# Second attention: mixing the queries of groups 1 to 3 in one VectorE operation, and spreading them by GpSimd

## The chip, the cores and the metric

The kernel runs as one program on the 8 cores of one Trainium2 chip. Each of four batches has two cores, and each core computes two of the four tiles of 128 query tokens of its batch. The cores exchange nothing. The metric is device time in microseconds of the slowest core.

## The reference

A decoder of two layers, each of self-attention, cross-attention and a mixture of experts, all with residual additions and a layer norm ahead. The change lies in the self-attention of the second layer, with D = 128 and 16 heads of 8 columns:

```python
def _L1_attn_ref(x, w_qkv, w_out, b_out):
    D_MODEL, N_HEADS = 128, 16
    B, T, D = x.shape
    h = N_HEADS
    Hd = D // h
    qkv = jnp.einsum('btd,de->bte', x, w_qkv).reshape(B, T, 3, h, Hd)
    q = jnp.transpose(qkv[:, :, 0], (0, 2, 1, 3))
    k = jnp.transpose(qkv[:, :, 1], (0, 2, 1, 3))
    v = jnp.transpose(qkv[:, :, 2], (0, 2, 1, 3))
    logits = jnp.einsum('bhqd,bhkd->bhqk', q, k) / jnp.sqrt(Hd)
    logits = logits + (1.0 - jnp.tril(jnp.ones((T, T))))[None, None] * -10000000000.0
    attn = jax.nn.softmax(logits, axis=-1)
    out = jnp.einsum('bhqk,bhkd->bhqd', attn, v)
    out = jnp.transpose(out, (0, 2, 1, 3)).reshape(B, T, D)
    return jnp.einsum('btd,de->bte', out, w_out) + b_out

# in reference(): x is (4, 512, 128)
x = x + _L1_attn_ref(_layernorm(x, axis=-1), L1_attn_w_qkv, L1_attn_w_out, L1_attn_b_out)
```

## The kernel before

The program is six stages one after the other, one for each sub-layer; `stage_attention_1` (L1682) is the fourth. In a stage each engine has its own instruction stream, written out by hand, and waits on semaphores of the others; an engine takes its instructions strictly in the order written.

**Heads and groups.** The 16 heads are taken in four groups g of four. For a group, TensorE multiplies zqT (the normed query tokens, transposed) by a stacked weight into bank TB (`prepare(g, 0)`, L1923), so that head j of the group has its query columns in partitions 32j to 32j + 31, four copies of 8 columns each. ScalarE rounds this to `qhi` in the type fp32r (L1852), and VectorE's `prepare_q` (L1786 to L1794) forms, for each head j, either the rounded value or the remainder left by rounding, chosen by partition through the column `sel[0]`: `ps - sel * qhi` in one operation (L1791). The result goes to `qz[r][j]` with r = g % 2, a tile of 128 partitions that GpSimd has set to zero (`clear_queries`, L1755), and of which only the 32 partitions of head j are written. So one head's score is a product over all 128 partitions, in which the three other heads meet zeros. The keys of a group are made likewise, without padding, by `prepare(g, 1)` (L1920), ScalarE's `khi` (L1856) and VectorE's `prepare_k` into `ks[r]` (L1798). Queries and keys of groups 1 to 3 share bank TB: the key product of a group waits, through the semaphore qk_ready, until VectorE has read the query product.

**The loop over heads.** Scores run two heads ahead (AHEAD = 2). TensorE writes a head's two score tiles (L1932), VectorE adds the mask and takes the row's extreme (L1807), ScalarE takes the exponential into `prob` (L1864), TensorE transposes `prob` in two parts (L1947), ScalarE copies the first part (L1871) and VectorE the second (`evacuate`, L1821, tile a_pt) to SBUF. TensorE's second part of the next head waits for VectorE's copy of this one (pt_v). After each four heads TensorE multiplies by the values (L1961) and turns the result back to token order (L1973).

**The order around the change.** On VectorE, `prepare_q` of group 0 stands ahead of the loop, that of group 1 behind the scores of heads 0 and 1, and those of groups 2 and 3 in the iterations h = 3 and h = 7, two of the four operations ahead of `evacuate(h)` and two behind. `prepare_k` of groups 1, 2, 3 stands in h = 1, 5, 9. On TensorE the key products of groups 1, 2, 3 are at the end of h = 0, 4, 8, behind the transposes, and the first scores of these groups come in h = 2, 6, 10; `score` waits there for qk_ready.

**GpSimd** clears the eight `qz` tiles and `vpad`, makes `kb1` for the next stage, and then splits the dense weights of the last stage into two fp32r parts: `DenseWeights.split` (L191), two instructions for each of eight experts (L196 a cast, L198 a subtraction that waits for the cast). Its next instruction after that is the layer norm's power in the next stage (L312).

Of the kernel before, what the change touches and what calls it, by code (L numbers as in the profile page):

```python
# [8 lines left out]
ALU = mybir.AluOpType  # L9
ACT = mybir.ActivationFunctionType  # L10
AX = mybir.AxisListType.X
F32 = mybir.dt.float32
F32R = mybir.dt.float32r
# [3 lines left out]
P = 128  # L17
# [7 lines left out]
SQ = NQ * P  # L25
# [143 lines left out]
class DenseWeights:  # L169
# [18 lines left out]
        for n in range(self.LOADS):  # L188
            sp.wait_ge(self.loaded[n], 16)

    def split(self, pool, done):  # L191

        for n in range(self.LOADS):
            pool.wait_ge(self.loaded[n], 16)
            for e in range(n * self.PER_LOAD, (n + 1) * self.PER_LOAD):
                pool.tensor_copy(self.high[:, e, :], self.raw[:, e, 0:self.UP]).then_inc(done, 1)  # L196
                pool.wait_ge(done, 2 * e + 1)
                pool.tensor_tensor(self.low[:, e, :], self.raw[:, e, 0:self.UP], self.high[:, e, :].bitcast(F32), ALU.subtract).then_inc(done, 1)  # L198
# [110 lines left out]
def layernorm_pool(k, pool, tiles=NT):  # L309

    pool.wait_ge(k.var_ready, k.n_ln + 1)
    pool.tensor_tensor(k.rstd[:, 0:tiles], k.ve[:, 0:tiles], k.mhalf[:, 0:tiles], ALU.pow).then_inc(k.rstd_ready, 1)  # L312
# [1369 lines left out]
def stage_attention_1(k):  # L1682
# [12 lines left out]
    SB, PB, OB, TB = 0, 3, 6, 7  # L1695
# [3 lines left out]
    sel, mask, pick, wstack = k.constants1.sel, k.constants1.mask, k.constants1.pick, k.constants1.wstack  # L1699

    with ExitStack() as ctx:
        def sb(name, shape, dt=F32):
            return k.sb(ctx, "a1_" + name, shape, dt)
# [3 lines left out]
        qhi, khi = sb("qhi", [P, SQ], F32R), sb("khi", [P, S], F32R)  # L1707
        qz = [[sb(f"qz{r}{j}", [P, SQ], F32R) for j in range(4)] for r in range(2)]
# [9 lines left out]
        early = sb("early", [P, 1])  # L1718
        names = ("vpad_set q_zero picked zq_picked zTr zqTr zT_out zqT_out q_done k_done qhi_ready khi_ready qk_ready v_done "
                 "v_out score tile_scored exp_done ptr pt_a pt_v pv o_out turned o_scaled oscTr osc_out y_done "  # L1720
                 "ctx_keys ctx_keys_out dense_split")
        s = {n: k.sem("a1_" + n) for n in names.split()}
        ps = k.ps

# [11 lines left out]
        def with_queries(h):  # L1736

            g = h // 4 + 2
            return g if h % 4 == 3 and g < G else None
# [6 lines left out]
        with nc.Block(no_gpsimd_drain=True) as block:  # L1746
            @block.sync
            def _(sp):
                k.dense.load(k, sp)

            @block.gpsimd
            def _(pool):
                def clear_queries(r):
                    for j in range(4):
                        pool.memset(qz[r][j][:].bitcast(F32), 0.0).then_inc(s["q_zero"], 1)  # L1755

                clear_queries(0)
                layernorm_pool(k, pool)

                pool.wait_ge(s["zq_picked"], 2)  # L1760
                clear_queries(1)
                pool.memset(vpad[:].rearrange("p t h e -> p (t h e)"), 1.0).then_inc(s["vpad_set"], 1)

                pool.wait_ge(s["ctx_keys_out"], 1)
                local_mask = k.cross[1].local_mask
                pool.tensor_tensor(k.kb1[:], k.kT1[:].unsqueeze(1).to_broadcast([P, H1 // 2, KC]),
                                   local_mask[:].unsqueeze(2).to_broadcast([P, H1 // 2, KC]), ALU.mult).then_inc(k.keys_ready, 1)
                k.dense.split(pool, s["dense_split"])

            @block.vector  # L1770
            def _(v):
                layernorm_vector(k, v, k.x)

                step = inverted = chain(v, s["picked"])
                for src, dst in ((k.z, k.zq), (k.x, k.xq)):
                    for i, (even, odd) in enumerate((FIRST, SECOND)):
                        last = v.tensor_scalar(dst[:, i, :], src[:, even, :], pick[:, i, 0:1], None, ALU.mult)
                    step(last)
                    for i, (even, odd) in enumerate((FIRST, SECOND)):
                        last = v.scalar_tensor_tensor(dst[:, i, :], src[:, odd, :], pick[:, i, 1:2], dst[:, i, :], ALU.mult, ALU.add)  # L1780
                    if src is k.z:
                        last.then_inc(s["zq_picked"], 1)
                step(last)
                v.tensor_tensor(k.xq[:], k.xq[:], k.bo1[:].unsqueeze(1).to_broadcast([P, NQ, P]), ALU.add).then_inc(s["zq_picked"], 1)

                def prepare_q(g, j):  # L1786
                    r, rows = g % 2, slice(32 * j, 32 * j + 32)
                    if j == 0:
                        v.wait_ge(s["q_zero"], 4 if g == 0 else 8)
                        v.wait_ge(s["qhi_ready"], g + 1)  # L1790
                    last = v.scalar_tensor_tensor(qz[r][j][rows, :], qhi[rows, :].bitcast(F32), sel[0][rows, 0:1],  # L1791
                                                  ps[rows, TB, 0:SQ], ALU.mult, ALU.add)
                    if j == 3:
                        last.then_inc(s["qk_ready"], 1)  # L1794

                def prepare_k(g):
                    v.wait_ge(s["khi_ready"], g + 1)
                    v.scalar_tensor_tensor(ks[g % 2][:], khi[:].bitcast(F32), sel[1][:, 0:1], k.bank(key_bank(g)), ALU.mult,  # L1798
                                           ALU.add).then_inc(s["qk_ready"], 1)

                def score(h, i):
                    u = h * NQ + i
                    v.wait_ge(s["score"], u + 1)
                    if u >= 4:

                        v.wait_ge(s["exp_done"], u - 3)
                    v.tensor_tensor_reduce(sc[u % 4][:, 0:KEYS[i]], ps[:, SB + u % SCORES, 0:KEYS[i]],  # L1807
                                           mask[:, i, 0:KEYS[i]], -1.0, 3.0e38, ALU.add, ALU.min,
                                           nmax[:, h % RPROB, i:i + 1]).then_inc(s["tile_scored"], 1)

                def scale_values(g):
                    v.wait_ge(s["turned"], g + 1)
                    inverted(v.reciprocal(rsum[:, g, :, :], by_token()[:, :, :, HD1]))
                    v.tensor_tensor(osc[:, :, 4 * g:4 * g + 4, :], by_token()[:, :, :, 0:HD1],
                                    rsum[:, g, :, :].unsqueeze(3).to_broadcast([P, NQ, 4, HD1]), ALU.mult).then_inc(s["o_scaled"], 1)

                def evacuate(h):
                    v.wait_ge(s["ptr"], 2 * h + 2)
                    if h >= 8:
                        v.wait_ge(s["pv"], h // 4 - 1)  # L1820
                    v.tensor_copy(pt[h // 4 % 2][h % 4][:, EVAC[0]:], transposed_bank(h, 1)).then_inc(s["pt_v"], 1)  # L1821

                prepare_k(0)
                for j in range(4):
                    prepare_q(0, j)
                for h in range(AHEAD):
                    for i in range(NQ):
                        score(h, i)
                for j in range(4):
                    prepare_q(1, j)  # L1830
                for h in range(H1):
                    for i in range(NQ):
                        if h + AHEAD < H1:
                            score(h + AHEAD, i)
                        if i == 0 and with_keys(h - 1):
                            prepare_k(with_keys(h - 1))
                    for j in range(4):
                        if j == 2:
                            evacuate(h)
                        if with_queries(h):  # L1840
                            prepare_q(with_queries(h), j)
                    if h % 4 == 2 and h > 2:
                        scale_values(h // 4 - 1)
                scale_values(G - 1)
                v.wait_ge(s["y_done"], 1)
                v.tensor_tensor(k.xq[:], k.xq[:], ps[:, SB + 1, 0:SQ].rearrange("p (t n) -> p t n", n=P), ALU.add)
# [66 lines left out]
            def _(pe):  # L1913
# [12 lines left out]
                def score(h, i):  # L1926
                    r, j, u = h // 4 % 2, h % 4, h * NQ + i
                    if i == 0 and j == 0:
                        pe.wait_ge(s["qk_ready"], 2 * (h // 4) + 2)
                    if u >= SCORES:  # L1930
                        pe.wait_ge(s["tile_scored"], u - SCORES + 1)
                    pe.matmul(ps[:, SB + u % SCORES, 0:KEYS[i]], qz[r][j][:, i * P:(i + 1) * P], ks[r][:, 0:KEYS[i]],  # L1932
                              start=True, stop=True).then_inc(s["score"], 1)
# [398 lines left out]
```

## Time and profile before

| | us |
|---|---|
| median of 3 runs | 407.1 |
| the three runs | 405.54, 407.1, 430.28 |
| the profiled execution | 404.67 |
| its span, first to last instruction, slowest core (core 7) | 402.3 |
| spans of the eight cores | 396.3 to 402.3 |
| the second attention on core 7 | about 289 to 345 |

The profiled execution's time is 2.4 us more than its span: what lies around the instructions. All times of rows are counted from the start of the span of their core. An idle time in brackets is that of the engine ahead of the instruction, with the instruction that ended it. PEld is the loading of weights, which goes beside PE. A matmul in fp32 shows as two instructions. The ends of matmuls are modelled.

### The profile page before, as it was taken

The numbers are of one execution on the slowest core, as the hardware profiler recorded it, in microseconds if no ns is written. First come the engines' busy times: TensorE is split into PE (matmuls) and PEld (weight loads), VectorE is DVE, ScalarE is ACT, GpSimd is POOL, SyncE is SP. The second block draws the span as 40 slices with busy tenths as digits, with TensorE's granted clock in tenths as the row PEclk, the third lists the DMA queues.
The fourth block names the chain that finished last, engine by engine and source line by source line (L and its number), as shares of the span: only waits on it lengthen the run. The fifth ranks groups of instructions, "written<-read, shape, count | busy, mean of one in ns | idle before, by whom it ended". The sixth has DMA issues, their size and how long they took to land. (4 is left out here: it accounts for less than half of the span.)

```text
span 402.3 us, 6706 instructions; the slowest of 8 cores (396.3 to 402.3 us)
## 1 busy us (share of the span) xinstructions
PE 359.9 (89%) x2138; PEld 244.4 (61%) x2138; DVE 272.8 (68%) x706; ACT 261.4 (65%) x561; POOL 226.2 (56%) x279
## 2 busy tenths in 40 slices
PE   8987889999897978999999999999877878898895
PEld 3765556665683635767777777765355555464684
DVE  4886687778318657589776666686379685454995
ACT  3896777787213717998898898774248676271762
POOL 4401988865306861589998888879279100500353
PEclk9996999999999989999999999999889899598999
DMA  7720000000000031623323312110360000000000
GB/s 165 132 70 2 1 2 0 2 2 0 2 1 2 2 80 30 169 67 103 104 69 90 104 57 75 54 52 2 95 218 1 2 1 2 2 1 2 0 2 13
DMA packets 28498, 17.86 MB, mean 44 GB/s; under 512 B 3560, under 2 KB 27568, under 8 KB 28464
## 3 DMA queue, kind: packets, MB, share of 16 engines
q1 hardware_dynamic: 28464, 17.44, 16.1%
q8 instruction: 17, 0.28, 0.3%
q14 instruction: 17, 0.14, 0.1%
HBM read 17.30 MB, written 0.13 MB: 43 GB/s over the span
## 5 line engine op out<-in xcount | busy, mean ns | idle before, releaser
L1604 ACT ACTIVATE f_act_h<-ps 128x512 f32<-128x512 f32 x80 | 47.2, 599 | 12.8 <-PE ps L256 10.6
L1620 DVE TENSOR_TENSOR f_hid<-f_act_h,ps 128x512 f32<-128x512 f32 x80 | 50.6, 676 | 4.0 <-PE ps L1499 4.0
L1467 POOL TENSOR_TENSOR f_hl<-f_hid,f_hh 128x512 fp32r<-128x512 f32 x39 | 50.8, 1307 | 2.6 <-ACT f_hh L1576 2.6
L1624 DVE TENSOR_TENSOR f_hl<-f_hid,f_hh 128x512 fp32r<-128x512 f32 x34 | 33.0, 969 | 26.7 <-ACT f_hh L1576 26.2
L1576 ACT ACTIVATE f_hh<-f_hid 128x512 fp32r<-128x512 f32 x73 | 45.9, 630 | 6.0 <-DVE f_hid L1620 6.0
L498 POOL TENSOR_SCALAR a_prob<-a_prob,a_rsum 128x130 f32<-128x130 f32 (+3 forms) x64 | 35.9, 577 | 18.2 <-DVE a_rsum L736 18.2
L1459 POOL TENSOR_TENSOR f_gl<-f_raw_g,f_gh 128x512 fp32r<-128x512 f32 x20 | 30.2, 1510 | 17.1 <-ACT f_gh L1560 17.1
L612 ACT ACTIVATE a_prob<-a_sc,a_nmax 128x130 f32<-128x130 f32 (+3 forms) x64 | 35.3, 554 | 7.0 <-DVE a_nmax L729 6.8
L729 DVE CUSTOM_DVE_ANT_0 a_sc<-ps,a_bias 128x130 f32<-128x130 f32 (+3 forms) x64 | 28.2, 486 | 10.3 <-PE ps L851 6.4
L312 POOL TENSOR_TENSOR ln_rstd<-ln_var_eps,mhalf 128x4 f32<-128x4 f32 (+1 forms) x6 | 5.5, 920 | 49.2 <-DVE ln_var_eps L293 48.3
L254 PE MATMUL ps<-f_hh,f_dh 128*128 128x512 f32 x73 | 32.7, 448 | 0.0
L254 PE MATMUL ps<-f_xh,f_gh 128*128 128x512 f32 x80 | 32.4, 405 | 0.2 <-POOL f_gl L1459 0.2
L1463 POOL TENSOR_TENSOR f_dl<-f_raw_d,f_dh 128x512 fp32r<-128x512 f32 x20 | 28.0, 1398 | 7.1 <-ACT f_dh L1567 7.1
L255 PE MATMUL ps<-f_xh,f_gl 128*128 128x512 f32 x80 | 31.7, 396 | 0.0
L256 PE MATMUL ps<-f_xl,f_gh 128*128 128x512 f32 x80 | 31.6, 395 | 0.0
L743 DVE COPY a_pt<-ps 128x384 f32<-128x384 f32 (+1 forms) x40 | 22.2, 576 | 13.3 <-PE ps L860 13.3
L262 PE MATMUL ps<-nothing 128*128 128x512 bf16 x84 | 26.7, 478 | 2.7 <-PEq L1024 1.4
L256 PE MATMUL ps<-f_hl,f_dh 128*128 128x512 f32 x73 | 28.8, 395 | 0.0
L255 PE MATMUL ps<-f_hh,f_dl 128*128 128x512 f32 x73 | 28.6, 391 | 0.0
L860 PE MATMUL ps<-ident,a_prob 128*128 128x128 f32 x160 | 23.0, 281 | 3.8 <-POOL a_prob L498 2.3
L851 PE MATMUL ps<-a_kT,a_qT 64*128 64x130 f32 (+4 forms) x160 | 25.0, 438 | 0.6 <-DVE a_nmax L729 0.6
L860 PEld LDWEIGHTS ps<-ident,a_prob 128*128 128x128 f32 x160 | 17.2, 141 | 13.1 <-issue 6.3
(354 smaller groups left out, 888.8 us busy)
## 6 DMA issues: line engine op xcount, KB each, us to landing
f_raw_g<-in_expert_gates SPq DMA_DIRECT2D x20, 256.0 KB, 3.4
f_raw_d<-in_expert_downs SPq DMA_DIRECT2D x20, 256.0 KB, 3.1
f_dense<-in_dense_pairs SPq DMA_DIRECT2D x4, 768.0 KB, 7.3
a_qn<-in_L_attn_w_q SPq DMA_DIRECT2D x1, 512.0 KB, 5.3
a_kn<-in_L_attn_w_kv SPq DMA_DIRECT2D x1, 512.0 KB, 8.0
a_vv<-in_L_attn_w_kv SPq DMA_DIRECT2D x1, 512.0 KB, 8.9
a_wo<-in_L_attn_w_out SPq DMA_DIRECT2D x1, 512.0 KB, 5.6
x_resid<-in_x SPq DMA_DIRECT2D x1, 256.0 KB, 2.7
```

The costliest lines, as they stand in the source:

```text
L254: pe.matmul(out, lh, rh, start=start, stop=False, skip_group_check=skip)
L255: pe.matmul(out, ll, rh, start=False, stop=False, skip_group_check=skip)
L256: return pe.matmul(out, lh, rl, start=False, stop=stop, skip_group_check=skip)
L498: last = pool.tensor_scalar(prob[:, g % 2, e, i, 0:keys(i)], prob[:, g % 2, e, i, 0:keys(i)], rsum[:, g % 2, e, i:i + 1], 0.0, ALU.mult, A ...
L612: act.activation(prob[:, g % 2, e, i, 0:keys(i)], sc[e][i][:], ACT.Exp, scale=-1.0, bias=nmax[:, g % 2, e, i:i + 1], accum_out=sums[:, g % ...
L860: last = pe.transpose(ps[:, bank, at:at + P], prob[:, h // 2 % 2, h % 2, i, NULLS + kt * P:NULLS + (kt + 1) * P], k.ident[:])
L1459: pool.tensor_tensor(gl[g % WR][:], raw_g[g % WR][:], gh[g % WR][:].bitcast(F32), ALU.subtract).then_inc(s["gl_out"], 1)
L1467: pool.tensor_tensor(hl[w % R][:], hid[w % R][:], hh[w % R][:].bitcast(F32), ALU.subtract).then_inc(s["hl_odd"], 1)
L1576: act.activation(hh[w % R][:], hid[w % R][:], ACT.Copy).then_inc(s["hh_done"], 1)
L1604: act.activation(act_h[w % RA][:], k.bank(HB[w % len(HB)]), ACT.Silu).then_inc(s["act_done"], 1)
L1620: v.tensor_tensor(hid[w % R][:], act_h[w % RA][:], k.bank(CB[w % len(CB)]), ALU.mult).then_inc(s["hid_done"], 1)
L1624: v.tensor_tensor(hl[w % R][:], hid[w % R][:], hh[w % R][:].bitcast(F32), ALU.subtract).then_inc(s["hl_even"], 1)
```

## The change

For groups 1 to 3, `mix_queries` makes one operation on 128 partitions and 256 columns into a new tile `qmix[g % 2]`. GpSimd then copies each head's 32 partitions to `qz[g % 2][j]`, each copy waiting for the one before (`spread_queries`). TensorE's first score of a group waits for the four copies (q_spread). GpSimd's split of the dense weights is cut in two halves of four experts: spread 1, experts 0 to 3, spread 2, experts 4 to 7, spread 3. On VectorE the mixing of groups 2 and 3 stands whole ahead of `evacuate(h)`. Group 0 stays with `prepare_q`.

```diff
@@ DenseWeights
-    def split(self, pool, done):
-        for n in range(self.LOADS):
+    def split(self, pool, done, first, end):
+        for n in range(first, end):
             pool.wait_ge(self.loaded[n], 16)
             for e in range(n * self.PER_LOAD, (n + 1) * self.PER_LOAD):
                 pool.tensor_copy(self.high[:, e, :], self.raw[:, e, 0:self.UP]).then_inc(done, 1)
@@ stage_attention_1
+        qmix = [sb(f"qmix{r}", [P, SQ], F32R) for r in range(2)]
@@ gpsimd
-                k.dense.split(pool, s["dense_split"])
+                def spread_queries(g):
+                    if g == 1:
+                        pool.wait_ge(k.keys_ready, 1)
+                    else:
+                        pool.wait_ge(s["dense_split"], 8 * (g - 1))
+                    pool.wait_ge(s["qk_ready"], 2 * g + 1)
+                    for j in range(4):
+                        rows = slice(32 * j, 32 * j + 32)
+                        if j:
+                            pool.wait_ge(s["q_spread"], 4 * (g - 1) + j)
+                        pool.tensor_copy(qz[g % 2][j][rows, :], qmix[g % 2][rows, :]).then_inc(s["q_spread"], 1)
+                    pool.wait_ge(s["q_spread"], 4 * g)
+
+                spread_queries(1)
+                k.dense.split(pool, s["dense_split"], 0, 2)
+                spread_queries(2)
+                k.dense.split(pool, s["dense_split"], 2, 4)
+                spread_queries(3)
@@ vector
                 def prepare_q(g, j):
                     r, rows = g % 2, slice(32 * j, 32 * j + 32)
                     if j == 0:
-                        v.wait_ge(s["q_zero"], 4 if g == 0 else 8)
+                        v.wait_ge(s["q_zero"], 4)
                         v.wait_ge(s["qhi_ready"], g + 1)
                     last = v.scalar_tensor_tensor(qz[r][j][rows, :], qhi[rows, :].bitcast(F32), sel[0][rows, 0:1],
                                                   ps[rows, TB, 0:SQ], ALU.mult, ALU.add)
                     if j == 3:
                         last.then_inc(s["qk_ready"], 1)
+
+                def mix_queries(g):
+                    v.wait_ge(s["qhi_ready"], g + 1)
+                    if g == 3:
+                        v.wait_ge(s["q_spread"], 4)
+                    v.scalar_tensor_tensor(qmix[g % 2][:], qhi[:].bitcast(F32), sel[0][:, 0:1], ps[:, TB, 0:SQ], ALU.mult,
+                                           ALU.add).then_inc(s["qk_ready"], 1)
...
-                for j in range(4):
-                    prepare_q(1, j)
+                mix_queries(1)
                 for h in range(H1):
                     for i in range(NQ):
                         if h + AHEAD < H1:
                             score(h + AHEAD, i)
                         if i == 0 and with_keys(h - 1):
                             prepare_k(with_keys(h - 1))
-                    for j in range(4):
-                        if j == 2:
-                            evacuate(h)
-                        if with_queries(h):
-                            prepare_q(with_queries(h), j)
+                    if with_queries(h):
+                        mix_queries(with_queries(h))
+                    evacuate(h)
@@ tensor, score(h, i)
                     if i == 0 and j == 0:
                         pe.wait_ge(s["qk_ready"], 2 * (h // 4) + 2)
+                        if h:
+                            pe.wait_ge(s["q_spread"], 4 * (h // 4))
```

## Rows read from the trace of the kernel before

**Rows 1.** Windows, second attention: busy us (instructions) by engine, clock, DMA

```profile
294.00:345.00 51.00, 38.74 (x296) 26.85 (x297) 34.72 (x112) 32.23 (x63) 18.63 (x22) 0.92 0.08 26
```

**Rows 2.** Waits from 295 to 345 us: total us, times, longest us

```profile
PE ps L1947 <- DVE a_pt L1821: 2.3, 3, 1.1
...
PE ps L1920 <- DVE a_qz L1791: 2.0, 3, 0.8
```

**Rows 3.** Timeline of VectorE: start, us, line, operation, tiles, [idle, releaser]

```profile
295.77 0.75 DVE L1798 SCALAR_TENSOR_TENSOR a_ks<-a_khi,a_sel,ps 128x512 fp32r<-128x512 f32 x1 [1.66 <-ACT a_khi L1856]
296.43 1.95 DVE L1791 SCALAR_TENSOR_TENSOR a_qz<-a_qhi,a_sel,ps 32x256 fp32r<-32x256 f32 x4
...
301.53 1.95 DVE L1791 SCALAR_TENSOR_TENSOR a_qz<-a_qhi,a_sel,ps 32x256 fp32r<-32x256 f32 x4 [0.65 <-ACT a_qhi L1852]
...
309.90 0.95 DVE L1791 SCALAR_TENSOR_TENSOR a_qz<-a_qhi,a_sel,ps 32x256 fp32r<-32x256 f32 x2
310.87 0.42 DVE L1821 COPY a_pt<-ps 128x256 f32<-128x256 f32 x1
311.32 0.98 DVE L1791 SCALAR_TENSOR_TENSOR a_qz<-a_qhi,a_sel,ps 32x256 fp32r<-32x256 f32 x2
```

**Rows 4.** Timeline of TensorE's matmuls, core 7

```profile
303.53 1.12 PE L1920 MATMUL ps<-a_zT,a_wstackk 128*128 128x512 f32 x2 [0.84 <-DVE a_qz L1791]
...
306.63 0.39 PE L1932 MATMUL ps<-a_ks,a_qz 128*128 128x256 f32 x1 [0.96 <-DVE a_ks L1798]
...
311.35 0.44 PE L1947 MATMUL ps<-ident,a_prob 128*128 128x128 f32 x2 [0.91 <-DVE a_pt L1821]
312.36 1.90 PE L1920 MATMUL ps<-a_zT,a_wstackk 128*128 128x512 f32 x2 [0.57 <-DVE a_qz L1791]
...
317.52 0.39 PE L1932 MATMUL ps<-a_ks,a_qz 128*128 128x256 f32 x1
...
324.96 1.13 PE L1920 MATMUL ps<-a_zT,a_wstackk 128*128 128x512 f32 x2 [0.58 <-DVE a_qz L1791]
...
328.47 0.39 PE L1932 MATMUL ps<-a_ks,a_qz 128*128 128x256 f32 x1
```

**Rows 5.** Timeline of ScalarE

```profile
303.98 1.34 ACT L1864 ACTIVATE a_prob<-a_sc,a_nmax 128x256 f32<-128x256 f32 x2 [1.06 <-DVE a_nmax L1807]
```

**Rows 6.** Groups of VectorE by shape: count, busy us, mean ns, idle before

```profile
L1791 DVE SCALAR_TENSOR_TENSOR a_qz<-a_qhi,a_sel,ps 32x256 fp32r<-32x256 f32 x16 | 7.6, 477 | 0.9 <-ACT a_qhi L1852 0.7
...
L1798 DVE SCALAR_TENSOR_TENSOR a_ks<-a_khi,a_sel,ps 128x512 fp32r<-128x512 f32 x4 | 3.0, 748 | 2.8 <-ACT a_khi L1856 2.8
...
L1780 DVE SCALAR_TENSOR_TENSOR ln_out_query<-ln_out,a_pick,ln_out_query 128x128 f32<-128x128 f32 x2 | 0.6, 347 | 0.0
```

**Rows 7.** Groups of GpSimd by shape

```profile
L2092 POOL TENSOR_TENSOR f_hidw<-f_hid,f_ce 128x256 f32<-128x256 f32 x16 | 12.0, 760 | 18.0 <-ACT f_ce L2173 13.8 <-DVE f_hid L2215 3.5 <-PE ps L2148 0.7
...
L196 POOL CAST f_wh<-f_dense 128x512 fp32r<-128x512 f32 x8 | 4.9, 609 | 0.0
...
L330 POOL CAST ident_bf<-ident 128x128 bf16<-128x128 f32 x1 | 0.3, 290 | 0.1
```

**Rows 8.** Timeline of GpSimd

```profile
298.11 0.61 POOL L196 CAST f_wh<-f_dense 128x512 fp32r<-128x512 f32 x1
298.80 1.28 POOL L198 TENSOR_TENSOR f_wl<-f_dense,f_wh 128x512 fp32r<-128x512 f32 x1
...
305.75 0.61 POOL L196 CAST f_wh<-f_dense 128x512 fp32r<-128x512 f32 x1
```

**Rows 9.** Timelines of TensorE, key products: core 4, group 1; core 1, group 2

```profile
303.23 2.08 PE L1920 MATMUL ps<-a_zT,a_wstackk 128*128 128x512 f32 x2 [0.36 <-DVE a_qz L1791]
...
312.48 1.13 PE L1920 MATMUL ps<-a_zT,a_wstackk 128*128 128x512 f32 x2 [0.58 <-DVE a_qz L1791]
```

**Rows 10.** Windows of core 7 and of core 1; PEclk: last but two

```profile
314.00:316.00 2.00, 2.00 (x9) 1.54 (x7) 1.37 (x4) 1.37 (x4) 0.00 (x0) 0.50 0.04 8
...
310.00:316.00 6.00, 4.53 (x50) 2.72 (x47) 5.31 (x16) 4.41 (x9) 3.38 (x4) 1.00 0.02 4
```

More of the change, by code:

```diff
@@ L1720, in stage_attention_1 @@
                  "v_out score tile_scored exp_done ptr pt_a pt_v pv o_out turned o_scaled oscTr osc_out y_done "
-                 "ctx_keys ctx_keys_out dense_split")
+                 "ctx_keys ctx_keys_out dense_split q_spread")
+        qmix = [sb(f"qmix{r}", [P, SQ], F32R) for r in range(2)]
         s = {n: k.sem("a1_" + n) for n in names.split()}
```

## The prediction

> **What bounds the kernel now.** I read the page first: over the whole span TensorE is the busiest engine and VectorE the next. That is a mean over six stages, so the second view is the table of windows for the second attention alone, 294 to 345 us: TensorE 38.7 of 51 us, VectorE 34.7, GpSimd 18.6 [rows 1]. No engine is full. The stage is a relay between TensorE, VectorE and ScalarE, and what counts is which wait ends last. The third view, the waits of this stretch, shows two entries that belong to this change: TensorE's transposes of probabilities (L1947) wait for VectorE's copy a_pt (L1821), 2.3 us in 3 waits, and the key product of the next group (L1920) waits for VectorE's a_qz (L1791), 2.0 us in 3 waits [rows 2]. Fourth, the timelines of the three engines around these waits, for each of the groups 1 to 3. Their readings follow with the steps.
>
> The chain of waits on the page ends in the last stage and says nothing of this one. But the stages follow one another, the weights of the last one are in SBUF long before, and nothing after the stage waits for a DMA, so I let a gain at its end pass on whole.
>
> **What goes: twelve VectorE instructions become three.** `prepare_q` is four instructions on 32 partitions, 477 ns each, started one behind the other: 1.95 us a group [rows 3, 6]. The new `mix_queries` has the same form on 128 partitions. No row has exactly that, but L1798 is the same operation on 128 partitions and 512 columns, 748 ns [rows 6]. L1780, the same on 128 columns, takes 347 ns [rows 6]; 401 ns for 384 columns more makes 0.48 us at 256, the price of the 32-partition one, so partitions seem to cost nothing. I take 0.48 us; bounds are 0.42, the 128x256 copy of L1821 [rows 3], and 0.75, L1798 itself. VectorE saves 1.95 - 0.48 = 1.47 us a group, 4.4 us in all (3.6 with 0.75). That is the ceiling.
>
> One place where a rule would change the sum: a_ks takes 0.75 us, yet the next instruction starts 0.66 behind it, an overlap of 0.09, while four a_qz take 1.95, so no overlap [rows 3]. The Trainium skill ("VectorE: DVE Perf Modes", section "Two Vector instructions with no wait between them") says that an instruction whose operands begin in another group of 32 partitions than those before it is held until they have finished. By that rule the new instruction, which begins at partition 0, also gives back that 0.09 us, 0.3 us over three groups, and the gain below would be 3.1 in place of 2.8.
>
> **What of it lies on the path.** *Group 1.* The mixing runs from 301.53 to 303.48 [rows 3]. Behind it stands the next head's score, then ScalarE's exp, which starts at 303.98 after 1.06 us of idling [rows 5], then ScalarE's copy of the keys, then a_ks, then TensorE's first score of group 1 at 306.63 [rows 4]. TensorE's key product stands idle 0.84 us as well [rows 4]. With the mixing done at 302.01 the exp is limited by ScalarE's own earlier copy, so it moves by its whole idle time, 1.06 us, and the score comes at about 305.57. But this is core 7. On core 4 the key product waits only 0.36 us and then takes 2.08 us where core 7 needs 1.12 [rows 4, 9], as at half speed; its end, not the exp, releases ScalarE, and only 0.36 us can be gained. The cores end close together, so I take the middle, 0.7 us.
>
> *Group 2.* VectorE does two of the four at 309.90, the copy of head 3 at 310.87, the other two at 311.32 [rows 3]. TensorE waits 0.91 us for the copy, transposes for 0.44 from 311.35, then waits 0.57 us for the mixing and starts the key product at 312.36 [rows 4]. After the change: mixing to 310.38, copy from there, so 0.49 earlier; the transposes from 310.86 to 311.30, and the key product at once, since the mixing is long done. Gain 312.36 - 311.30 = 1.06 us. The two waits add up to 1.48; 0.42 of that stays, as the mixing still stands ahead of the copy. *Group 3* repeats the pattern (waits of 1.1 and 0.58 us [rows 2, 4]): 1.03 us.
>
> Sum: 0.7 + 1.06 + 1.03 = 2.8 us.
>
> **What is added: twelve GpSimd copies and two waits.** The trace has no 32x256 copy on GpSimd. The nearest rows are CAST 128x512 at 609 ns and CAST 128x128 at 290 [rows 7], 0.83 ns a column, so 0.40 us for 256 columns if 32 partitions cost as much as 128. Each copy waits for the one before; the dense split shows 0.08 us between an instruction and one that waits for it [rows 8]. Four copies: 1.9 us. Bounds for one copy: 0.29 and 0.76, a two-input 128x256 operation [rows 7].
>
> They must be hidden, and three things hide them. *Spread 1* starts at 302.1 (GpSimd now waits there, with the dense split queued behind) and ends at 304.0; TensorE wants it at 305.57. *Spread 2* stands behind four experts of the split, 7.64 us in the trace [rows 8], so 304.0 + 7.7 = 311.7, and ends at 313.6. TensorE wants it at its score of group 2: 317.52 before [rows 4], less 1.06 and 1.06, so 315.4. *Spread 3*: four more experts to 321.3, the copies to 323.2; wanted at 328.47 [rows 4] less 3.2, so 325.3. Slack is 1.6, 1.8 and 2.1 us: cost zero. Without that cover each would cost up to 1.9 us.
>
> The dense split ends at about 321 in place of 313.5. Its result is for the last stage, and GpSimd has nothing behind it in the stage: cost zero. The lost wait for q_zero 8 and the new wait of the third mixing for spread 1 find their condition long met. The bank that the mixing reads is freed by qk_ready as before, only sooner.
>
> **The forecast.** The profiled execution took 404.67 us, so its own sum is 401.9. The runs shown stand at 405.54 and 407.1, 0.9 and 2.4 above it. I set the forecast against the middle of these three: 405.5 - 2.8 = 402.7 us.
>
> **The rivals.**
>
> *Late spread, ending slower.* The place is spread 3 at the first score of group 3. If four copies with their waits take c, spread 3 ends at 302.1 + 15.4 + 3c (two halves of the split lie in it) and is late by 3c - 7.8 us, so from c = 2.6, a copy of 0.57 us; spread 2 is late from c = 2.8, by less. At 0.76 a copy c is 3.4 and the delay 2.3 us: a gain of 0.5 is left. All 2.8 us are gone at c = 3.5, 0.80 us a copy, and above that the kernel is slower: at 1.28 us, the two-input split of an expert [rows 8], c is 5.4 and the delay 8.5 us, so 405.5 + 5.7 = 411. Against it: both one-input casts, of half and of twice this width, give 0.61 at most. 10%.
>
> *TensorE keeps its clock.* On core 7 the granted clock falls to 0.50, 1.2 GHz, at 314 to 316, right after the two waits of group 2, and from the key product to the first score of the next group it is 5.16 us where group 3 takes 3.51 [rows 4, 10]: 1.65 us. With shorter waits that stretch may stay at 2.4 GHz, which gives 402.7 - 1.65 = 401.0 (spreads 2 and 3 are then nearly due: slack 0.1 and 0.5 us). On core 1 the key product waits as long, 0.58 us, and the clock stays at 1.00 [rows 9, 10], so these gaps alone do not decide it. The Trainium skill ("TensorE: Matmul & The Clock Gate", section "HAM oscillation") has idle gaps of TensorE throttle the clock, and by that rule shorter waits are worth more than themselves. 15%.
>
> *Absorbed.* VectorE is earlier, but ScalarE or a half-clock TensorE ends last in each group, as on core 4 in group 1; only 0.36 a group comes through: 405.5 - 1.1 = 404.4. For it: ScalarE is as busy as VectorE in the stage, 32.2 against 34.7 us [rows 1]. Against it: in groups 2 and 3 VectorE's a_qz is what TensorE waits for. 15%.
>
> **Chances and range.** The forecast has 60%, its own range being 401 to 404. The range reaches down to 404.67 less the ceiling of 4.4, 400.2, which takes in the clock, and up to the absorbed case on the higher timed run with some late spread, 406.7. Two per cent, about what a measurement of this kernel can tell from no change, is 8 us, more than the ceiling: faster by over that 3% (clock changes in later stages on top), slower 3% (copies over 1.4 us), the same 94%.
>
> **What would show it.** Mixing: three 128x256 rows near 0.48 us. Copies: twelve rows near 0.40, the last step ending by 323. TensorE's waits for VectorE's queries ahead of the key products gone, those for a_pt near 0.4 us, and no wait of L1932 for GpSimd. The last VectorE instruction of the stage about 2.8 us nearer to its first. Copies over 0.6 us, or TensorE waiting for them, would show the forecast wrong; so would new half-clock stretches in the stage.

## The result and the profile after

The changed kernel took 400.16 us (median of four runs, 399.57 to 402.28) against 406.75 of the kernel before on the same chip: a ratio of 0.9862, 95% interval 0.9821 to 0.9904, or 5.6 us (3.9 to 7.3) where 2.8 were forecast. One of the four runs before, 430.28 us, fell into a slower state of the chip and stays out of the ratio. The gain is under the two per cent that the prediction took as its mark, as it had expected with 94%; the interval shows that there is a gain. The profiled execution took 399.57 us, its slowest core again core 7, with a span of 397.6 us (before 402.3). The window of the stage on core 7 answers to [rows 1], though it takes in 1.1 us more of the stage's beginning. Over the whole stage, from its first statistics instruction to that of the next, VectorE's busy time fell from 39.4 to 34.9 us and GpSimd's rose from 20.7 to 25.5:

```profile
294.00:341.00 47.00, 38.39 (x301) 27.15 (x299) 31.63 (x108) 32.13 (x65) 23.46 (x34) 0.93 0.16 52
```

Groups by shape, VectorE and GpSimd, for [rows 6] and [rows 7]. The mixing costs what a 32-partition operation cost, 478 ns; a copy costs 392:

```profile
L1821 DVE SCALAR_TENSOR_TENSOR a_qmix<-a_qhi,a_sel,ps 128x256 fp32r<-128x256 f32 x3 | 1.4, 478 | 0.1
...
L1781 POOL CAST a_qz<-a_qmix 32x256 fp32r<-32x256 f32 x12 | 4.7, 392 | 3.0 <-DVE a_qmix L1821 2.3
```

Timeline of VectorE on core 7 around the mixings of groups 1 and 2 ([rows 3]). The next instruction starts 0.39 to 0.40 us behind each mixing, an overlap of some 0.09:

```profile
300.94 0.48 DVE L1821 SCALAR_TENSOR_TENSOR a_qmix<-a_qhi,a_sel,ps 128x256 fp32r<-128x256 f32 x1
301.34 0.42 DVE L1835 CUSTOM_DVE_ANT_0 a_sc<-ps,a_mask 128x256 f32<-128x256 f32 x1
...
309.03 0.48 DVE L1821 SCALAR_TENSOR_TENSOR a_qmix<-a_qhi,a_sel,ps 128x256 fp32r<-128x256 f32 x1
309.42 0.42 DVE L1849 COPY a_pt<-ps 128x256 f32<-128x256 f32 x1
309.76 0.41 DVE L1835 CUSTOM_DVE_ANT_0 a_sc<-ps,a_mask 128x256 f32<-128x256 f32 x1
```

TensorE on core 7 ([rows 4]): the wait for the copy is 0.32 us in place of 0.91, and the key product follows with no wait:

```profile
309.89 0.44 PE L1974 MATMUL ps<-ident,a_prob 128*128 128x128 f32 x2 [0.32 <-DVE a_pt L1849]
310.17 1.02 PE L1945 MATMUL ps<-a_zT,a_wstackk 128*128 128x512 f32 x2
...
313.57 0.39 PE L1959 MATMUL ps<-a_ks,a_qz 128*128 128x256 f32 x1
```

GpSimd on core 7: the three spreads of 1.76 us each, and its next instruction, in the next stage, 18.9 us behind:

```profile
301.56 1.76 POOL L1781 CAST a_qz<-a_qmix 32x256 fp32r<-32x256 f32 x4 [2.28 <-DVE a_qmix L1821]
...
311.15 1.76 POOL L1781 CAST a_qz<-a_qmix 32x256 fp32r<-32x256 f32 x4
...
320.73 1.76 POOL L1781 CAST a_qz<-a_qmix 32x256 fp32r<-32x256 f32 x4
341.38 0.70 POOL L312 TENSOR_TENSOR ln_rstd<-ln_var_eps,mhalf 128x2 f32<-128x2 f32 x1 [18.89 <-DVE ln_var_eps L293]
```

**Where the time went.** The time of the slowest core mixes this stage with later ones, so from here the measure is the stage itself: from its first statistics instruction on VectorE (L284) to that of the next stage, mean over eight cores. It fell from 55.68 to 51.24 us, 4.4 us. The interval of 3.9 to 7.3 takes this in; where the rest of the 5.6 comes from is not shown. In the profiled executions the later stages took 56.6 us before and 55.6 after on average, with 10.3 and 8.2 us at half clock; half-clock time here is twice the length of a window times one minus its mean granted clock, which the view prints with two decimals, so it is good to about half a microsecond over a stage. In a second profile of the changed kernel they took 56.4.

The stage can be cut at the four key operands a_ks, so that a_ks 0 to 1 is the stretch of group 1, and so on. Its half-clock time differs from core to core, so the middle columns take the cores that ran the stretch at full clock:

| kernel | a_ks 0 to 1 | 1 to 2 | 2 to 3 | stage, mean of 8 | half clock, mean |
|---|---|---|---|---|---|
| before | - | 8.82 | 11.58 | 55.68 | 8.7 |
| changed | - | 7.38 | 9.86 | 51.24 | 6.8 |
| order only | 9.58 | 8.82 | 11.58 | 55.38 | 6.1 |
| mixing four times | - | 8.28 | 11.04 | 53.46 | 5.0 |
| group 1 alone | 8.18 | 8.82 | 11.59 | 54.21 | 6.0 |
| split late | - | 8.82 | 11.58 | 55.71 | 8.8 |
| copies twice | 8.18 | 7.4 to 7.6 | 14.7 | 55.38 | 10.5 |
| copy first | 8.19 | 7.39 | 9.86 | 50.93 | 5.4 |
| head by head | 7.94 | 7.39 | 9.86 | 49.84 | 1.8 |
| both of these | 7.94 | 7.39 | 9.86 | 50.20 | 3.3 |
| changed, again | 8.18 | 7.38 | 9.86 | 50.48 | 3.6 |
| changed, filled | 8.18 | 7.38 | 9.86 | 49.60 | 0.3 |
| before, filled | 9.58 | 8.82 | 11.57 | 55.17 | 4.0 |
| head by head, again | 7.94 | 7.38 | 9.86 | 50.29 | 3.7 |

In the row of the copies done twice, 2 to 3 is the mean of the eight cores, as each of them had half-clock time there. A row is one profiled execution.

### The profile page after: what moved, and what is told of

Read it like the earlier page. It is cut to its first block and busy times, and to the rows that moved or that the text cites. A ratio compares the mean times of both kernels' runs of the same rounds, so it can differ in the third digit from the quotient of the medians.

```text
span 397.6 us, 6713 instructions; the slowest of 8 cores (394.0 to 397.6 us)
## 1 busy us (share of the span) xinstructions
PE 360.2 (91%) x2138; PEld 245.1 (62%) x2138; DVE 268.3 (67%) x697; ACT 261.3 (66%) x561; POOL 231.0 (58%) x291
```

## The experiments

**The order alone.** In the kernel before:

```diff
                     for j in range(4):
-                        if j == 2:
-                            evacuate(h)
                         if with_queries(h):
                             prepare_q(with_queries(h), j)
+                    evacuate(h)
```

> The kernel before with one thing changed: the four 32-partition operations of groups 2 and 3 stand whole ahead of the copy evacuate(h), as the mixing does in the changed kernel. Measure: length of the second attention, from its first statistics instruction to that of the next stage, mean of eight cores (before 55.7 us, changed kernel 51.2). Relay theory (VectorE's time counts through TensorE's transposes and key product): the copy comes 0.97 us later, the key product about 0.25 us later in each of two groups, so 56.0 to 56.5. Rival (the order gave the part of the gain that the sum lacked): shorter than before by 0.5 to 1, so 54.7 to 55.2.

Neither: groups 2 and 3 take 8.82 and 11.58 us as before. The key product of group 2 did come 0.28 us later behind the key operand of group 1 (6.80 for 6.52 us on cores at full clock), but the key operand of group 2 did not. The key operand of group 1, the key product and the key operand of group 2 on core 2:

```profile
307.19 0.75 DVE L1798 SCALAR_TENSOR_TENSOR a_ks<-a_khi,a_sel,ps 128x512 fp32r<-128x512 f32 x1 [0.58 <-ACT a_khi L1855]
...
314.00 1.02 PE L1919 MATMUL ps<-a_zT,a_wstackk 128*128 128x512 f32 x2
...
316.01 0.75 DVE L1798 SCALAR_TENSOR_TENSOR a_ks<-a_khi,a_sel,ps 128x512 fp32r<-128x512 f32 x1 [0.41 <-ACT a_khi L1855]
```

ScalarE on core 2 shows why. Its exponentials, ahead of its copy of the keys, still wait 1.07, 1.11 and 1.58 us for VectorE's scores:

```profile
305.34 1.34 ACT L1863 ACTIVATE a_prob<-a_sc,a_nmax 128x256 f32<-128x256 f32 x2 [1.07 <-DVE a_nmax L1807]
306.58 0.58 ACT L1855 ACTIVATE a_khi<-ps 128x512 fp32r<-128x512 f32 x1
...
314.17 1.33 ACT L1863 ACTIVATE a_prob<-a_sc,a_nmax 128x256 f32<-128x256 f32 x2 [1.11 <-DVE a_nmax L1807]
...
325.74 1.33 ACT L1863 ACTIVATE a_prob<-a_sc,a_nmax 128x256 f32<-128x256 f32 x2 [1.58 <-DVE a_nmax L1807]
```

The key product has slack; what ends last is the line through VectorE's score, ScalarE's exponentials and its copy of the keys.

**VectorE's time given back.** In the changed kernel:

```diff
+        junk = [sb(f"junk{r}", [P, SQ], F32R) for r in range(3)]
...
+                    for r in range(3):
+                        v.scalar_tensor_tensor(junk[r][:], qhi[:].bitcast(F32), sel[0][:, 0:1], ps[:, TB, 0:SQ], ALU.mult, ALU.add)
                     v.scalar_tensor_tensor(qmix[g % 2][:], ...
```

> The changed kernel with each mixing done four times, three of them into tiles that nobody reads: GpSimd's copies, the order and the dense split stay as changed, VectorE gets back 3 x 0.39 = 1.17 us a group. Relay theory: nearly all of it comes back on the path, stage length 51.2 + 3.3 = 54.5 (54 to 55.5). Rival (the gain comes from GpSimd's new schedule, the order or the clock): 51 to 52.5.

The stage went to 53.46 us, 0.5 under the band and 1.0 above the rival's. The mean is again mixed with the clock (5.0 us at half clock for 6.8); at full clock groups 2 and 3 lost 0.90 and 1.18 us where 1.17 were added to VectorE, and kept 0.54 us of their gain each. On core 1 the exponentials wait again, each 0.54 to 0.55 us less than in the kernel before:

```profile
303.13 1.33 ACT L1892 ACTIVATE a_prob<-a_sc,a_nmax 128x256 f32<-128x256 f32 x2 [0.53 <-DVE a_nmax L1838]
...
311.59 1.34 ACT L1892 ACTIVATE a_prob<-a_sc,a_nmax 128x256 f32<-128x256 f32 x2 [0.56 <-DVE a_nmax L1838]
...
322.64 1.34 ACT L1892 ACTIVATE a_prob<-a_sc,a_nmax 128x256 f32<-128x256 f32 x2 [1.03 <-DVE a_nmax L1838]
```

VectorE's rows at group 2 show that four mixings and the copy take 1.90 us to the next score, 309.23 to 311.13:

```profile
309.23 1.26 DVE L1823 SCALAR_TENSOR_TENSOR a_junk<-a_qhi,a_sel,ps 128x256 fp32r<-128x256 f32 x3
310.41 0.48 DVE L1824 SCALAR_TENSOR_TENSOR a_qmix<-a_qhi,a_sel,ps 128x256 fp32r<-128x256 f32 x1
310.80 0.42 DVE L1852 COPY a_pt<-ps 128x256 f32<-128x256 f32 x1
311.13 0.42 DVE L1838 CUSTOM_DVE_ANT_0 a_sc<-ps,a_mask 128x256 f32<-128x256 f32 x1
```

So VectorE's time is the cause, with GpSimd's schedule, the order and the spread left as in the changed kernel.

**One group alone.** Only `mix_queries(1)` and `spread_queries(1)` kept; `prepare_q` for groups 2 and 3:

```diff
-                spread_queries(2)
                 k.dense.split(pool, s["dense_split"], 2, 4)
-                spread_queries(3)
...
-                    if with_queries(h):
-                        mix_queries(with_queries(h))
-                    evacuate(h)
+                    for j in range(4):
+                        if j == 2:
+                            evacuate(h)
+                        if with_queries(h):
+                            prepare_q(with_queries(h), j)
```

> Only group 1 is mixed and spread; groups 2 and 3 are prepared on VectorE as before, and the dense split runs on without a second and third spread. Relay theory, with the groups adding up: stage length 55.7 - 1.0 = 54.7 (54.3 to 55.0), the stretch between the key operands of groups 0 and 1 as in the changed kernel (8.9 us, before 9.9), those of groups 2 and 3 as before (9.0 and 11.8). Rival (earlier scores at the start let the whole loop run faster): under 54.

54.21 us, slightly under the band (clock again: 6.0 us for 8.7), with groups 2 and 3 at 8.82 and 11.59 as before. The groups add up.

**The split moved alone.** In the kernel before:

```diff
-                k.dense.split(pool, s["dense_split"])
+                pool.wait_ge(s["qk_ready"], 3)
+                k.dense.split(pool, s["dense_split"], 0, 2)
+                pool.wait_ge(s["qk_ready"], 5)
+                k.dense.split(pool, s["dense_split"], 2, 4)
```

> The kernel before with only GpSimd's dense split moved: first half behind the queries of group 1, second half behind those of group 2, no copies. Relay theory: nothing waits for the split in this stage, 55.7 us (55.3 to 56.1). Rival (VectorE or TensorE run faster early in the stage while GpSimd is idle): 54.5 to 55.2.

55.71 us, the kernel before to 0.03. Moving the split costs nothing and brings nothing.

**The copies doubled.** In the changed kernel:

```diff
+                        pool.tensor_copy(qz[g % 2][j][rows, :], qmix[g % 2][rows, :]).then_inc(s["q_twice"], 1)
+                        pool.wait_ge(s["q_twice"], 4 * (g - 1) + j + 1)
                         pool.tensor_copy(qz[g % 2][j][rows, :], qmix[g % 2][rows, :]).then_inc(s["q_spread"], 1)
```

> The changed kernel with each of GpSimd's twelve copies done twice, one waiting for the other, so 3.5 us a spread in place of 1.76. In the changed kernel spread 1 ends 2.4 us, spread 2 0.7 us and spread 3 2.1 us ahead of the first score that waits for it (core 7). If the spread is hidden by that slack and by nothing else: spread 1 still hidden, spread 2 late by about 2.9 us, spread 3 by little more, stage length 51.2 + 3 = 54.2 (53 to 55), with TensorE's first scores of groups 2 and 3 released by GpSimd. Rival (scores of these groups are held by something later anyway): 51 to 52.

55.38 us on average, 54.7 to 57.2 by core, over the band of 53 to 55, with 10.5 us at half clock: the slack is what hides the spread, and it is short. On core 4 the last copy of spread 2 ends at 317.76, and TensorE, idle for 3.69 us, starts the first score of group 2 behind it. GpSimd's row first, then TensorE's; the profile names no releaser there ("issue"):

```profile
317.36 0.40 POOL L1783 CAST a_qz<-a_qmix 32x256 fp32r<-32x256 f32 x1
```

```profile
317.86 0.36 PE L1961 MATMUL ps<-a_ks,a_qz 128*128 128x256 f32 x1 [3.69 <-issue]
```

The delay of 2.9 us was worked out from core 7, which had lost time at half clock; at full clock the scores are due sooner.

**Copy ahead of the mixing.** In the changed kernel:

```diff
+                    evacuate(h)
                     if with_queries(h):
                         mix_queries(with_queries(h))
-                    evacuate(h)
```

> The changed kernel with the copy evacuate(h) ahead of the mixing of groups 2 and 3 in place of behind it. Relay theory: TensorE's transposes start 0.39 us earlier, the key product is then released by the mixing and comes 0.27 us earlier in each of two groups: stage length 50.7 (50.5 to 51.0), TensorE's wait for the copy gone there. Rival (the keys now wait for ScalarE's exponentials, as the shorter wait for them hints): 51.2.

The key product of group 2 came 0.28 us earlier (4.93 for 5.21 us behind the key operand of group 1), the next key operand not at all (7.39): the rival. The same three rows on core 1:

```profile
303.32 0.75 DVE L1826 SCALAR_TENSOR_TENSOR a_ks<-a_khi,a_sel,ps 128x512 fp32r<-128x512 f32 x1 [0.68 <-ACT a_khi L1881]
...
308.25 1.13 PE L1945 MATMUL ps<-a_zT,a_wstackk 128*128 128x512 f32 x2
...
310.71 0.75 DVE L1826 SCALAR_TENSOR_TENSOR a_ks<-a_khi,a_sel,ps 128x512 fp32r<-128x512 f32 x1 [0.74 <-ACT a_khi L1881]
```

The mean of 50.93 lies in the band of the theory that failed, by the clock alone: the changed kernel itself gave 51.24 and 50.48.

**Group 0 head by head.** In the changed kernel, three of four semaphore signals of group 0 go to q_head, and VectorE takes the scores of head 0 between:

```diff
-                for j in range(4):
-                    prepare_q(0, j)
-                for h in range(AHEAD):
-                    for i in range(NQ):
-                        score(h, i)
+                prepare_q(0, 0)
+                prepare_q(0, 1)
+                for i in range(NQ):
+                    score(0, i)
+                prepare_q(0, 2)
+                prepare_q(0, 3)
+                for i in range(NQ):
+                    score(1, i)
...
@@ tensor
+                    if i == 0 and h < 3:
+                        pe.wait_ge(s["q_head"], h + 1)
```

> The changed kernel, and in group 0 each head's padded queries release that head's score alone, with the third and fourth head prepared behind the scores of the first. TensorE's wait of 2.0 us for the first score shrinks by 1.5. Relay theory: VectorE has only 0.6 us of idle time between the first key operand and the mixing of group 1, so 0.3 to 0.5 us come through: 50.8 us. Rival (the first score sets the pace): 1.5 us, 49.8.

> Both of the last two edits on the changed kernel. Relay theory: the gains add, stage length 50.2 us, time 1 us under the changed kernel, ratio to the kernel before 0.984 (0.980 to 0.988). Rival: as the changed kernel, 51.2 us and 0.986.

The mean of 49.84 us looked like the rival's 1.5. But six cores had no half-clock time at all, where all eight of the changed kernel had 4.1 to 7.2 us. At full clock group 1 takes 7.94 us for 8.18, which is 0.24, a little under the 0.3 to 0.5 expected. With both edits the stage took 50.20 us, as expected, but by the clock again: its stretches at full clock are those of head by head alone, so the copy first adds nothing. The ratio was 0.9827 (0.9749 to 0.9905).

**The clock levelled.** Four more runs separate the edits from the clock. The filling, in either kernel:

```diff
                 last.then_inc(s["v_done"], 1)
+                keep_busy(k, pe, PB + 1, 6)
```

> The changed kernel once more, beside the next two. Its stage had 4.1 to 7.2 us at half clock on all eight cores. If that belongs to the kernel: again 6 to 8 us on nearly all cores, stage length 51.2 (50.8 to 51.6). If it was chance: clearly other values, 49.6 on several cores.

> The changed kernel with six matmuls of zeros (keep_busy, 128x512 in bf16) on TensorE ahead of the first score, where it idles 2.0 us waiting for the queries of group 0; they write a bank that is free then. Clock theory: the half-clock stretch at the start of the stage follows that idling, so it goes on most cores, and the stage takes 49.6 to 50.2 us on average. Rival (the clock falls for another reason, and head by head gains by its earlier scores): 51.2, half-clock time as in the changed kernel.

> The same filling in the kernel before. Clock theory: its half-clock time of 8.7 us in the stage falls to 2 or less on most cores, stage length 53.5 to 54.2; the difference to the filled changed kernel, 4.1 us, is then the change's gain without the clock (group 1 about 1.0, group 2 1.4, group 3 1.7). Rival (waits of groups 2 and 3 drop the clock by themselves in this kernel): half-clock time stays over 5 us.

> The version that releases the scores of group 0 head by head, timed: stage length 49.4 on six cores of eight in one look, mean 49.8. If the gain belongs to it, again 49.4 to 50.2 and 1.0 to 1.5 us under the changed kernel, ratio to the kernel before 0.983; rival (chance of the clock): 51.2 and 0.987.

The changed kernel again: four cores without any half-clock time, the others with about 7 us, 50.48 on average. So the half-clock time of one kernel differs from run to run, and most of head by head's 49.84 was chance; its second profile gave 50.29. Filled, all eight cores of the changed kernel took 49.59 to 49.62 us with at most 1.0 us at half clock. From a_ks 0 to 1, right behind the filling, no core of the two filled kernels has half-clock time; without it all eight cores of the kernel before have some, all eight of the changed one, and four in its second profile. In the kernel before the filling levelled group 1 alone (9.58 on all cores): it still had 4.0 us on average and not the 2 expected, so half of the expectation fell. On three cores 3.4 us of it lie ahead of a_ks 0, and so ahead of the filling; on five the clock fell between a_ks 1 and 3. But at full clock its stretches are all there, 9.58 on four cores of the run with the order alone too, which has no filling. The difference of the two filled kernels is the change without the clock: 9.58 - 8.18 = 1.40, 8.82 - 7.38 = 1.44, 11.57 - 9.86 = 1.71, together 4.55 us. By the same count the stage before takes 49.60 + 4.55 = 54.15 us at full clock, so in the first two profiles half clock cost it 1.5 us (55.68) and the changed kernel 1.6 (51.24): the clock gave nothing to the 4.4.

On core 4 of the two filled kernels ScalarE shows the gain. Before, filled, then TensorE's key product of group 2, whose modelled end at 313.52 is 0.56 us ahead of the copy that takes it up (L1856 at 314.08):

```profile
304.02 1.33 ACT L1864 ACTIVATE a_prob<-a_sc,a_nmax 128x256 f32<-128x256 f32 x2 [1.07 <-DVE a_nmax L1807]
305.26 0.58 ACT L1856 ACTIVATE a_khi<-ps 128x512 fp32r<-128x512 f32 x1
...
312.84 1.33 ACT L1864 ACTIVATE a_prob<-a_sc,a_nmax 128x256 f32<-128x256 f32 x2 [1.11 <-DVE a_nmax L1807]
314.08 0.58 ACT L1856 ACTIVATE a_khi<-ps 128x512 fp32r<-128x512 f32 x1
...
324.42 1.33 ACT L1864 ACTIVATE a_prob<-a_sc,a_nmax 128x256 f32<-128x256 f32 x2 [1.58 <-DVE a_nmax L1807]
```

```profile
312.40 1.12 PE L1920 MATMUL ps<-a_zT,a_wstackk 128*128 128x512 f32 x2 [0.58 <-DVE a_qz L1791]
```

Changed, filled. None of the pairs waits any more; each starts 0.1 us ahead of the end of the instruction before it, and the first two take 0.2 us less, as their second exponential follows closer. Wait, overlap and shorter pair make 1.38, 1.43 and 1.72 us, the gains of the three groups to within 0.02:

```profile
302.74 1.12 ACT L1889 ACTIVATE a_prob<-a_sc,a_nmax 128x256 f32<-128x256 f32 x2
303.75 0.58 ACT L1881 ACTIVATE a_khi<-ps 128x512 fp32r<-128x512 f32 x1
...
310.11 1.13 ACT L1889 ACTIVATE a_prob<-a_sc,a_nmax 128x256 f32<-128x256 f32 x2
...
319.79 1.30 ACT L1889 ACTIVATE a_prob<-a_sc,a_nmax 128x256 f32<-128x256 f32 x2
```

**Timed versions.** Timed once more against the kernel before, the changed kernel came to 0.9872 (0.9765 to 0.998), filled to 0.9829 (0.9781 to 0.9878), head by head to 0.9858 (0.9757 to 0.9958). The stage of the filled one is shorter on every core; that the whole kernel is faster than the changed one, these intervals do not show.

## Why the prediction was right or wrong

**Price of the mixing: right.** 0.48 us, as taken: 478 ns on 128 partitions, 477 on 32.

**The ceiling of 4.4 us: too low.** VectorE gained more than durations. From the first query operation of group 2 to the next score it is 0.73 us now (309.03 to 309.76) and was 2.44 on core 7 before (309.90 in [rows 3] to the score that followed at 312.34): 1.71, of which 1.47 is the duration. Group 3 gives the same and group 1 1.58, together 5.0 us. The run with the mixing four times takes this apart: with four operations on 128 partitions the stretch is 1.90 us, so three operations fewer are worth 1.17, and 0.54 (0.41 in group 1) is left for the start of all of them at partition 0; the order alone left the stretch at 2.44 (311.26 to 313.70 on core 2). By the rule in the Trainium skill ("VectorE: DVE Perf Modes", section "Two Vector instructions with no wait between them"), an instruction is held when an input or its output begins in another group of 32 partitions than the last one in the same memory did. The trace agrees: four 128-partition mixings started 0.39 us apart, four 32-partition ones 0.49, and the instruction behind the copy came 0.34 us after it in place of 0.45. Counted so, four instructions were held in group 1, the score among them, and with the copy five in groups 2 and 3, some 0.1 us each. I had counted one such change a group, at 0.09 us.

**The path of groups 2 and 3: the step that failed.** The prediction says "and the key product at once, since the mixing is long done. Gain 312.36 - 311.30 = 1.06 us." The key product did start 1.32 us sooner behind the mixing (1.14 us for 2.46). But I had stopped there. ScalarE copies the product only behind the exponentials of the head before, and these waited for VectorE's scores, which moved by 1.71. The runs with the order changed and with the copy first move the key product by 0.28 us either way and the key operand not at all; giving VectorE time back moves the key operand, and leaves both groups 0.54 us, which is 1.71 less the 1.17 given back. So the groups gave 1.44 and 1.71 us where 1.06 and 1.03 were taken; in group 2 ScalarE's own queue stops the exponentials before all of the 1.71 is used. In group 1 I had followed this very line.

**Group 1, 0.7 as a mean over clock states: low.** It gave 1.01 us on average in the first profile and 1.40 at full clock; the 1.06 us of idling [rows 5] left out that the pair of exponentials overlaps the instruction before it by 0.1 us and shortens by 0.2.

**The spread and the split: right, for a narrower reason.** A copy took 0.39 us for the 0.40 estimated, a spread 1.76 for 1.9, and the split moved at no cost. But the slack of 1.8 us at spread 2 held for half clock alone: at full clock TensorE waits for the last copy, 0.43 us on core 4 of the filled kernel, where spread 2 ends at 313.38; the profile names no releaser:

```profile
313.48 0.36 PE L1959 MATMUL ps<-a_ks,a_qz 128*128 128x256 f32 x1 [0.43 <-issue]
```

Cores 2 and 5 show the same in the first profile. TensorE waiting for the copies was one of the signs that were to show the forecast wrong. It costs nothing here, since a_ks of group 2 to the third mixing is 6.82 us in both filled kernels.

**The clock as a rival.** Half-clock time did fall, from 8.7 to 6.8 and 3.6 us in the two profiles of the changed kernel, but it was not needed: without it the gain is 4.55 us. The stretch in which the prediction saw the clock fall, from a_ks 1 to 2 on core 7, did run at full clock now. But cores 0 and 1 spent 3.4 us at half clock between a_ks 2 and 3, where they had spent none: new half-clock stretches, which were another sign that was to show the forecast wrong. The Trainium skill ("TensorE: Matmul & The Clock Gate", section "HAM oscillation") has idle gaps of TensorE throttle the clock. The filled runs agree for the gap at the start of the stage, where 2.0 us of idling became 0.7. Behind the shorter waits of groups 2 and 3 the clock still fell on three of eight cores in either profile of the changed kernel, so they alone did not decide it.

**The size.** 2.8 us became 4.4 in the stage and 5.6 in time. The ceiling, the path of two groups and group 1 were all taken too small, so the errors added up. The median of 400.16 stands at the very end of the range, 400.2 once rounded, and below the likeliest case's own 401 to 404. That the range reaches it is luck: this end is the ceiling of 4.4, which VectorE's 5.0 us passed, taken off 404.67, an execution faster than all the timed runs (405.54 and more).

## What to carry to other kernels

Follow a freed wait to the operand that the next stage of the relay needs, and through every engine that has a hand in it: the instruction whose wait disappears in the profile may have slack, while another engine's idle time, here ScalarE's 1.07, 1.11 and 1.58 us, is most of the gain. Work that an engine with idle time can do in the shadow of such a line costs nothing, but take the slack from a core at full clock. Where the clock differs by core, compare stretches between two fixed instructions on cores in the same state before reading a mean.

## What had not been expected of the hardware

With six matmuls of zeros ahead of the first score, which left 0.7 of 2.0 us of idle time, TensorE ran at 2.4 GHz from there to the last key operand on all eight cores of the changed kernel; without them the same kernel spent about 7 us of the stage at 1.2 GHz on most of its cores in one profile and on half of them in another. They could do nothing for time at half clock ahead of them, which three cores of the filled kernel before still had. The later stages spent between about 3 and 23 us at half clock in these profiles and took 54.7 to 61.4 us by core, a spread wider than the whole gain. Whether cutting the split into other portions, so that spread 2 has more slack at full clock, brings anything was not tried.
